# Sample 0's first steps of the self attention made inside the first experts stage

**Profile.** How to read it: one execution, slowest core, us unless ns; L and a number is a source line. 1 busy time by engine, 2 the same in 40 slices (tenths; PEclk the granted TensorE clock), 3 DMA queues, 4 the chain that set the end, 5 groups by cost and what they waited for, 6 DMA issues and landing times. The chain is left out here.

```text
span 1400.4 us, 19205 instructions
## 1 busy us (share of the span) xinstructions
PE 1159.3 (83%) x6788; PEld 743.3 (53%) x6788; DVE 896.7 (64%) x2279; ACT 671.8 (48%) x1057; POOL 339.5 (24%) x311
## 2 busy tenths in 40 slices
PE   5897999975989888898896798887589979796894
PEld 3343788862444444444443365554466767574434
DVE  6744988986778657766743555444367654857646
ACT  3665545541566555564573366666132311433661
POOL 4212200000235324333434223444110000104112
PEclk9996999996799998998998678889779976796995
DMA  6212000007435334333400475330100000002011
GB/s 162 87 24 94 3 1 1 1 1 189 105 113 136 91 93 105 90 91 93 103 1 1 141 203 155 93 103 1 51 0 1 1 15 1 14 1 59 23 24 31
DMA packets 53038, 87.59 MB, mean 63 GB/s; under 512 B 10071, under 2 KB 16351, under 8 KB 52559
## 3 DMA queue, kind: packets, MB, share of 16 engines
q1 hardware_dynamic: 52287, 85.92, 22.8%
q10 hardware_dynamic: 656, 0.44, 0.1%
HBM read 51.59 MB, written 27.49 MB: 56 GB/s over the span
## 5 line engine op out<-in xcount | busy, mean ns | idle before, releaser
L1998 DVE TENSOR_REDUCE s_score_max<-banks 128x1 f32<-128x512 f32 x256 | 166.6, 685 | 88.4 <-PE banks L1657 88.1
L1853 ACT ACTIVATE s_weights<-banks 128x512 f32<-128x512 f32 x256 | 141.1, 595 | 130.1 <-PE banks L1675 129.5
L1657 PE MATMUL banks<-s_k_stack,s_q_stack 96*128 96x512 f32 x256 | 116.9, 467 | 39.9 <-DVE s_score_max L1998 21.6
L1954 POOL TENSOR_TENSOR s_masked<-s_weights,consts 128x512 f32<-128x512 f32 x64 | 82.1, 1283 | 234.6 <-ACT s_weights L1853 234.4
L1675 PE MATMUL banks<-s_q_stack,s_k_stack 104*128 104x512 f32 x256 | 117.4, 465 | 9.6 <-ACT s_q_stack L1844 4.4
L399 POOL TENSOR_TENSOR rstd<-var_eps,consts 128x4 f32<-128x4 f32 x28 | 29.6, 1057 | 314.4 <-DVE var_eps L391 308.7
L1675 PEld LDWEIGHTS banks<-s_q_stack,s_k_stack 104*128 104x128 f32 x256 | 50.6, 199 | 83.8 <-ACT s_weights L1853 55.6
L1657 PEld LDWEIGHTS banks<-s_k_stack,s_q_stack 96*128 96x128 f32 x256 | 53.6, 210 | 69.4 <-DVE s_score_max L1998 40.5
L1518 POOL TENSOR_TENSOR rstd<-var_eps,consts 128x4 f32<-128x4 f32 x24 | 24.3, 1013 | 270.2 <-DVE var_eps L1510 154.9
L1292 ACT ACTIVATE e_gate_silu<-e_gate_clipped 128x512 f32<-128x512 f32 x64 | 40.4, 631 | 68.8 <-DVE e_gate_clipped L1361 68.8
L1213 PEld LDWEIGHTS banks<-e_w,e_hidden 128*128 128x128 f32 x512 | 66.8, 194 | 8.3 <-issue 1.8
(11 more groups left out here) (420 smaller groups left out, 2993.6 us busy)
## 6 DMA issues: line engine op xcount, KB each, us to landing
s_q_stack<-qk_scratch SPq DMA_DIRECT2D x48, 256.0 KB, 4.0
s_k_stack<-qk_scratch SPq DMA_DIRECT2D x48, 256.0 KB, 6.3
w_q_stack<-qk_scratch SPq DMA_DIRECT2D x48, 256.0 KB, 4.3
qk_scratch<-w_q_parts SPq DMA_DIRECT2D x32, 256.0 KB, 2.4
qk_scratch<-normT_hi SPq DMA_DIRECT2D x26, 256.0 KB, 2.0
qk_scratch<-normT_lo SPq DMA_DIRECT2D x26, 256.0 KB, 2.3
L0x_q_stack<-L0x_q_parts SPq DMA_DIRECT2D x48, 64.0 KB, 2.0
qk_scratch<-s_weights SPq DMA_DIRECT2D x12, 256.0 KB, 3.6
```

The lines of the kernel that those rows point to most:

```text
L1657: pe.matmul(bank, qs[0:STK, n % 3, lane, t * P:t * P + P], ks[0:STK, n % 3, lane, :], start=True, stop=True)\
L1853: a.activation(weights(i)[:, lane, :], bank, ACT.Exp, scale=scale).then_inc(b.A.free, 1)
L1954: g.tensor_tensor(pm[:, i % 2, :, :], weights(i)[:, :, kt * P:(kt + 1) * P], core.K("mask").unsqueeze(1).to_broadcast([P, 4, P]), ALU.mult ...
L1998: v.tensor_reduce(mx[:, n % 2, t, lane:lane + 1], bank, AX, ALU.max).then_inc(b.D.free, 1)
```

**Old kernel.**

| | before |
|---|---|
| time, median of 3 runs | 1405.45 us |
| lowest, highest | 1400.27, 1405.88 us |
| profiled execution: its time, its span | 1402.14 us, 1400.4 us |
| busy TensorE (PE) | 1159.3 us (83%) |
| busy VectorE (DVE) | 896.7 us (64%) |
| busy ScalarE (ACT) | 671.8 us (48%) |
| busy GpSimd (POOL) | 339.5 us (24%) |

**Task.**

```python
x = x + tanh(g_ffn[0]) * experts(layernorm(x))       # 8 experts, top 2
# second block, on layernorm(x):
x = _ln(xx, ln1_g, ln1_b)                            # xx = layernorm(x)
...
def _mha(x, y, ...):                                 # H = 16 heads of D = 32
    xn = _ln(x, lnx_g, lnx_b)
    yn = _ln(y, lny_g, lny_b)
    q = einsum('bsc,hcd->bhsd', xn, wq)
    k = einsum('btc,hcd->bhtd', yn, wk)
    v = einsum('btc,hcd->bhtd', yn, wv)
    a = softmax(einsum('bhsd,bhtd->bhst', q, k) * D ** (-0.5), axis=-1)
    a = a * mask                                     # causal, after the softmax
    ...
```

**Patch.** The experts stage gets, between its units, the following for sample 0: both norms of the self attention (VectorE at units 28, 31, 33 and 36, the power on GpSimd), the turn (TensorE at 39, ScalarE at 39, VectorE at 40), the four projections of steps 0 and 1 (TensorE and ScalarE at 43, 46, 49 and 52, VectorE one unit later), and the eight writes of their parts to the scratch in HBM. The self attention stage no longer makes these. Its queue issues the reads of steps 0 and 1 first and the writes of step 2 behind them; TensorE begins with the projections of step 2, and then makes the values. The second half of sample 1's outer norm (`inner(1)`) moves on VectorE from before the maxima of step 0 to behind them. The other lines of the diff count the semaphores one lower, and take out waits for writes that are no longer in the stage.

```diff
 block_experts0, tensor
+            def turn_inner():
+                pe.wait_ge(s_xn, 1)
+                bank = b.S.fill(pe, "inner")
+                for i in range(NT):
+                    mm = pe.transpose(bank[:, i * P:(i + 1) * P], core.n[:, i, :], core.K("ident"))
+                mm.then_inc(b.S.full, 1)
+
+            def project(item):
+                m, kind = item
+                b.S.done(pe, "inner")
+                bank = b.S.fill(pe, ("proj", item))
+                product(pe, core, bank, ("a1q", "a1k")[kind], 0, m * P, m * P + P).then_inc(b.S.full, 1)
...
+                if j == 39:
+                    turn_inner()
+                if j in (43, 46, 49, 52):
+                    project(items[(j - 43) // 3])
                 down(j - 3)
...
 block_experts0, scalar
+                if j == 39:
+                    bank = b.S.read(a, "inner")
+                    a.activation(core.nh[:, 0, :], bank, ACT.Copy).then_inc(s_xhi, 1)
+                if j in (43, 46, 49, 52):
+                    m, kind = items[(j - 43) // 3]
+                    bank = b.S.read(a, ("proj", (m, kind)))
+                    k = 4 * kind + m
+                    a.activation(parts[:, m, kind, 0, :].bitcast(F32R), bank, ACT.Identity, bias=core.bias[:, k:k + 1])\
+                        .then_inc(s_phi, 1)
...
 block_experts0, gpsimd
+            outer.gpsimd(g, 0)
+            inner.gpsimd(g, 0)
...
 block_experts0, vector
+            def project(n):
+                m, kind = items[n]
+                bank = b.S.read(v, ("proj", (m, kind)))
+                v.wait_ge(s_phi, n + 1)
+                k = 4 * kind + m
+                v.scalar_tensor_tensor(parts[:, m, kind, 1, :].bitcast(F32R), bank, core.bias[:, k:k + 1],
+                                       parts[:, m, kind, 0, :], ALU.add, ALU.subtract).then_inc(b.S.free, 1)
...
+                if j == 28:
+                    v.wait_ge(s_x0, 1)
+                    outer.vector(v, 0, core.toks(core.x, 0))
+                if j == 31:
+                    outer.gains(v, ch, 0, acc(0), core.toks(core.x, 0), "ln1").then_inc(s_x1, 1)
+                if j == 33:
+                    v.wait_ge(s_x1, 1)
+                    inner.vector(v, 0, acc(0))
+                if j == 36:
+                    inner.apply(v, 0, core.toks(core.n, 0), acc(0)).then_inc(s_xn, 1)
+                if j == 40:
+                    bank = b.S.read(v, "inner")
+                    v.wait_ge(s_xhi, 1)
+                    v.tensor_tensor(core.nl[:, 0, :], bank, f32(core.nh[:, 0, :]), ALU.subtract).then_inc(b.S.free, 1)
+                if j in (44, 47, 50, 53):
+                    project((j - 44) // 3)
...
 block_experts0, sync
+            for m, kind in items:
+                b.S.done(sp, ("proj", (m, kind)))
+                for part in range(2):
+                    sp.dma_start(core.qkd[0, kind, m, part], parts[:, m, kind, part, :]).then_inc(s_qk, 16)
+            sp.wait_ge(s_qk, 16 * 8)
...
 block_self, tensor
-            turn(0)
-            for n in range(2):
-                for kind in range(2):
-                    project(n, kind)
+            for kind in range(2):
+                project(2, kind)
             for kt in range(NT):
                 project_values(0, kt)
-            for kind in range(2):
-                project(2, kind)
...
 block_self, scalar
             fill_key_ones(a, core, ks, "self").then_inc(s_ones, 1)
-            hi(0)
-            for n in range(3):
-                for kind in range(2):
-                    project(n, kind)
+            for kind in range(2):
+                project(2, kind)
...
 block_self, vector
-            outer.vector(v, 0, x(0))
-            inner(0)
-            inner_stats(0)
-            norm.apply(v, 0, xn, x1(0)).then_inc(s_n, 1)
-            lo(0)
-            for n in range(2):
-                for kind in range(2):
-                    project(n, kind)
+            for kind in range(2):
+                project(2, kind)
             for kt in range(NT):
                 project_values(0, kt)
-            for kind in range(2):
-                project(2, kind)
             outer.vector(v, 1, x(1))
-            inner(1)
             for piece in everything(0):
                 largest(piece)
             negate(0)
+            inner(1)
             for piece in everything(1)[:8]:
                 largest(piece)
...
 block_self, sync
-            write(0)
-            write(1)
             read(0)
+            read(1)
             write(2)
-            read(1)
             read(2)
```

More of the change, by code:

```diff
@@ L1147, in block_experts0 @@
         part = sb("combine_part", [P, HALF * NT, E0])
+        parts = sb("q_parts", [P, 2, 2, 2, T])
+        outer = Moments(b, "outer", 0, True)
+        inner = Moments(b, "inner", 1)
+        s_x0 = b.sem("x_first")
+        s_x1 = b.sem("x_inner")
+        s_xn = b.sem("x_inner_norm")
+        s_xhi = b.sem("x_inner_hi")
+        s_phi = b.sem("proj_hi")
+        s_qk = b.sem("q_out")
+        items = [(m, kind) for m in range(2) for kind in range(2)]
         lead = Lead(b, "lead", core.x, [b.D, b.D, b.S, b.S])
@@ L1400, in finish @@
                 x = core.toks(core.x, u)
-                v.scalar_tensor_tensor(x, acc(u), core.tg[:, 4:5], x, ALU.mult, ALU.add)
+                ins = v.scalar_tensor_tensor(x, acc(u), core.tg[:, 4:5], x, ALU.mult, ALU.add)
+                if u == 0:
+                    ins.then_inc(s_x0, 1)
+            def project(n):
[5 more added lines that the diff above has]
+                                       parts[:, m, kind, 0, :], ALU.add, ALU.subtract).then_inc(b.S.free, 1)
             lead.vector_stats(v, 0)
@@ L1480, with __init__ @@
 class Moments:
-    def __init__(self, b, name, slot, twice=False):
-        self.core, self.twice = b.core, twice
+    def __init__(self, b, name, slot, twice=False, ahead=0):
+        self.core, self.twice, self.ahead = b.core, twice, ahead
         self.at = slice(NT * slot, NT * slot + NT)
@@ L1503, in vector @@
         ins.then_inc(self.s_st, 1)
-        v.wait_ge(self.s_st, u + 1)
+        v.wait_ge(self.s_st, u + 1 - self.ahead)
         for i in range(NT):
@@ L1507, in vector @@
         ins.then_inc(self.s_mv, 1)
-        v.wait_ge(self.s_mv, u + 1)
+        v.wait_ge(self.s_mv, u + 1 - self.ahead)
         if self.twice:
@@ L1516, in gpsimd @@
         c = self.core
-        g.wait_ge(self.s_var, u + 1)
+        g.wait_ge(self.s_var, u + 1 - self.ahead)
         g.tensor_tensor(c.rstd[:, self.at], c.ve[:, self.at], c.K("half", 0, NT), ALU.pow).then_inc(self.s_rstd, 1)
     def apply(self, v, u, dst, src):
-        v.wait_ge(self.s_rstd, u + 1)
+        v.wait_ge(self.s_rstd, u + 1 - self.ahead)
         for i in range(NT):
@@ L1559, in block_self @@
         nh, nl, th, tl = core.nh4[:, 0, :], core.nl4[:, 0, :], core.nh4[:, 1, :], core.nl4[:, 1, :]
-        outer = Moments(b, "outer", 0, True)
-        norm = Moments(b, "norm", 1)
+        outer = Moments(b, "outer", 0, True, ahead=1)
+        norm = Moments(b, "norm", 1, ahead=1)
         tail = Moments(b, "tail", 2)
@@ L1628, in written @@
             for kind in kinds:
-                eng.wait_ge(s_out[kind][n % 2], 32 * (n // 2 + 1))
+                if n >= 2:
+                    eng.wait_ge(s_out[kind][n % 2], 32 * (n // 2))
         value_units = (5, 7, 8, 9)
@@ L1636, in block_self @@
         Q = Ring([core.psum[:, 4, :], core.psum[:, 6, :]], b.sem("Q_full"), b.sem("Q_free"))
-        def turn_ring(u):
-            return b.R if u else Q
         def pieces(i):
@@ L1706, in turn @@
             def turn(u):
-                pe.wait_ge(s_n, u + 1)
-                bank = turn_ring(u).fill(pe, ("turn", u))
+                pe.wait_ge(s_n, u)
+                bank = b.R.fill(pe, ("turn", u))
                 for i in range(NT):
                     mm = pe.transpose(bank[:, i * P:(i + 1) * P], xn[:, i, :], core.K("ident"))
-                mm.then_inc(turn_ring(u).full, 1)
+                mm.then_inc(b.R.full, 1)
             def three(out, first, second, stop=True):
@@ L1720, in project @@
                 w = ("a1q", "a1k")[kind]
-                turn_ring(u).done(pe, ("turn", u))
+                if u:
+                    b.R.done(pe, ("turn", u))
                 bank = proj_ring(n).fill(pe, item(n, kind))
@@ L1830, in hi @@
             def hi(u):
-                bank = turn_ring(u).read(a, ("turn", u))
+                bank = b.R.read(a, ("turn", u))
                 a.activation(nh, bank, ACT.Copy).then_inc(s_hi, 1)
@@ L1849, in exps @@
                     slot_free(a, place(i))
-                    if i < 3:
+                    if i == 2:
                         written(a, i)
@@ L1915, in biases @@
             def biases(u):
-                g.wait_ge(s_n, u + 1)
+                if u:
+                    g.wait_ge(s_n, u)
                 if u >= 2:
@@ L1943, in side @@
                     biases(u)
-            outer.gpsimd(g, 0)
```

(11 more changed lines are left out.)

**Predicted.** Bounds: nothing overlaps at the self attention's start, and TensorE and VectorE are nearly full in the experts. Gain 18.2 less cost 7.7 is 10.5 us, from 1405.45 some 1394; from the profiled 1402.14, 1393 us, range 1385 to 1402.

**Outcome.** The edit saved 0.6% of the run time.

The changed kernel took 1390.78 us (median of 19 runs, 1385.58 to 1405.13) against 1402.51 us (19 runs, 1394.13 to 1407.96) before: a ratio of 0.994, 95% interval 0.9919 to 0.996, so 0.6% or 8.4 us faster (5.6 to 11.4). The difference of the medians alone is 11.7 us. The one profiled execution lies at the slow end of its kernel's runs, 1405.13 us with a span of 1403.4 us; before it was 1402.14 us. So the two spans say nothing on the gain, and the stages have to be compared one by one.

The account below looks back on a forecast made before the run.

Parts of the forecast that it names:

- The gain: Start of the self attention: first maximum of a score 19.1 us earlier, 0.9 given back, so 18.2 us gained.
- the trip of the reads: Start of the self attention: 10.48 us from the reads' issue to the first maximum, giving 320.5 if issued at 310.06.
- the work behind the fill: After ScalarE's fill ends at 315.56: step 2's projections, then VectorE's rests, values and norm statistics; first maximum at 322.2.
- The half norm: Sample 1's norm, second half, in the score pass: some 2.3 us, partly hidden by a 1.41 us wait, 0.9 back.
- The cost: Experts stage: VectorE gets 9.92 us of new work with 2.22 us free, so 7.7 us of growth.
- TensorE's part: Experts stage: TensorE's share of the new work is smaller than VectorE's and lies under it.
- The way to slower: Experts: VectorE's lumps stall TensorE and its clock drops; 9.9 and 12 us lost against 18.2, about 1409; slower 0.04.

Follow-up runs that it names:

- the changed kernel's second trace: The changed kernel run once more with no edit, against the kernel before: 1393.19 us against 1400.96, ratio 0.9948 (0.9918 to 0.9977).

**Why the prediction was right, and which of its steps were off.**

**Main cause.** The kernel is faster because the serial start of the self attention was cut: with the norms, the turn, two steps' projections and their trip through HBM already made, the first maximum of a score comes 13.35 us after the stage's start and not 31.2. That is 17.9 us, and 17.2 at the first masked unit. (A masked unit is one of the stage's 64 products with the causal mask; the turn is the transposition of the normalised tile.) It is paid for with a longer experts stage, 6.7 to 7.2 us in the four traces with all of the new work, because TensorE and VectorE had next to no free time there. With the extra work in the experts but the old start kept, the kernel took 1.0036 of the time before (1.0011 to 1.0062); with the short start but without the extra work, two steps working on zeros in its place, 0.9905 (0.9876 to 0.9934); with both 0.994 (0.9919 to 0.996). 13.3 us gained less 5.0 paid is 8.3, beside 8.4 us measured; the closeness is luck, as each of the two is known to some 4 us. The prediction said 10.5 us less, 1393 us; measured were 1390.78, and by the ratio 8.4 us less. (1405.45 less 10.5 is 1394.95, some 1395 and not the 1394 that the prediction gave; its forecast hardly moves by it.)

**The gain, predicted 18.2 us: right to 1 us, its parts slightly off.** The prediction had the first maximum 12.1 us after the stage's start, behind ScalarE's fill of the key rows (5.5 us). It came at 13.35. That the fill, not the trip of the reads, sets the new start was right: with the fill put behind the two projections the first maximum came at 9.5 us, and TensorE then waited 2.14 us for the read. What the prediction didn't have is a wait on TensorE: the last two value blocks had to wait for PSUM banks (3.77 us) and were then made at half clock, and VectorE stood 1.14 and 0.59 us for them. That is 1.73 us, and only 1.2 are missing, because the work behind the fill was put 0.5 us too long. The clock in the stage's first 15 us was granted at 0.62 of full speed. The Trainium skill, page "TensorE: Matmul & The Clock Gate", section "What's actually happening", says that the default state is the throttled one and activity releases it. The trace agrees: a mean of 0.62 means that this start ran mostly at the lower of the two levels, 1.2 GHz. The half norm moved into the score pass was put at 0.9 us; the lead at the next step's first maximum was 17.15 after 17.87 at the first, so the lead shrank by 0.7. Had it stayed ahead of the first maximum, the rows put that maximum some 3.5 us later, an estimate that no run tried.

**What carries the gain.** Both halves of the moved work do. With the norms and the turn alone moved, the first maximum came 8.3 us earlier although they had taken 11.3 us of the old start, because the 5.5 us fill had run beside them and then stood alone. The other 9.6 us came with the projections, the transfers and that new place of the half norm. On the trip itself: with the fill out of the way, 9.0 us passed from the first read's issue to the first score, which then waited for the reads. The Trainium skill, page "DMA: Bandwidth & Descriptors", section "Anatomy of one DMA", fits a transfer as about 2.0 us plus its bytes at 436 GB/s, for transfers issued from GpSimd; for the six reads of 256 KB of one step, as one transfer, that would be an estimate of 5.6 us. The measurement, with six reads issued one after another and the next step's six behind them, is longer, and it decides.

**The cost, predicted 7.7 us: the size was right, the step behind it wrong.** The prediction took VectorE's 9.92 us of new work less 2.22 us free, and said that TensorE's part lies under that. It doesn't. With TensorE's part alone put in, nothing on VectorE, the experts stage grew by 3.4 us: a unit with a projection took 2.98 us and one without 2.28. VectorE set the growth only in the norms. There the two are seen to change places, busy time over the same 28 us in the kernel before and then in the changed one:

```profile
core 0: us, PE busy (x) PEld busy (x) DVE busy (x) ACT busy (x) POOL busy (x), PEclk, DMA share, GB/s
228.00:256.00 28.00, 28.00 (x172) 24.77 (x171) 26.78 (x62) 15.35 (x26) 0.00 (x0) 1.00 0.00 1
```

```profile
228.00:256.00 28.00, 24.65 (x151) 21.04 (x150) 27.81 (x76) 13.24 (x22) 2.12 (x2) 1.00 0.00 1
```

TensorE falls from 28.00 to 24.65 while VectorE is full, 27.81: 3.35 us lost, which is the growth that the norms leave. VectorE's new pieces cost less than they are long, as its work for two units takes 4.23 us when it runs without a pause and TensorE's pace is 4.56 for two: each pair gives 0.33 us back. A further 1 us goes with the turn and some 2.8 with the projections, where TensorE is the full engine again. Two errors cancelled, too much put down to VectorE and nothing to TensorE, so that the size came out right is luck.

**The way to slower, clock dips in the experts.** It didn't come: the granted clock was 1.00 from 200 to 300 us in the changed kernel, and the dip to 0.72 at 194 us was there before.

**What the prediction didn't have.** In the last units and the end of the self attention 5.7 us of the lead are gone: in the changed kernel's second trace the lead was 17.9 us at the 59th masked unit, 16.7 at the last and 12.2 at the stage's end. From the last masked unit on, the same instructions take 34.0 to 34.3 us in four kernels at a clock of 0.80, and 38.5 to 38.7 in four traces at 0.67. In all four long traces the clock fell earlier beside the same work, by 0.7 to 1.1 us: from 2.7 to 3.35 us after the start of the last masked unit it stood at 0.50 in them and still at 1.00 in the four short ones (read at 740.20 to 741.10 us in the changed kernel and 750.00 to 750.90 in the one before). And only the long ones had one more stretch at 0.50 some 21 us ahead of that unit (716.3 to 719.7 in the changed kernel), beside which the lead went from 17.9 to 16.7. The four long ones are those in which all of the new work is in the experts, though the code of the end is the same in all. What ties the two together isn't settled; no run tried it, and each kernel but the changed one was traced once.

The run times speak against a loss that every execution has. By the two stages of its traces, the others taken as equal, the changed kernel should gain 4.9 and 5.4 us; over its runs it gained 8.4 (5.6 to 11.4). With the new work but the old start the two stages were 11.0 us longer, and the kernel 5.0 slower (1.5 to 8.7); with the norms and the turn alone moved they were 7.7 us shorter, and the kernel 0.8 faster (4.1 faster to 2.5 slower). So the shortfall from 17.2 - 7.0 = 10.2 to 8.4 us can't be put down to that end: the interval holds 10.2 as well, and how often the long end comes isn't known.

**What to carry to other kernels.**

A serial start behind a barrier is worth moving even into a stage whose engines are full: 17.9 us of waiting were bought for 7 us of growth, because most of the start was not work but one engine after another and a trip through HBM. Price the growth by each engine in turn, piece by piece: in the full TensorE stream here three matmuls cost 0.70 us, all of their pace, and VectorE's new pieces cost what its slack until the next one didn't give back. And before counting the gain look for what had run in the shadow of the moved chain, here ScalarE's fill: it is the next bound, and moving it behind the projections gave another 3.85 us at the first maximum (one run, so its gain in time isn't shown).

**What the runs showed of the hardware that was not expected.**

- The same sequence of instructions at the end of the self attention took 34.0 us at a granted clock of 0.80 in one kernel and 38.5 us at 0.67 in another. The two traces of the changed kernel, which entered the stage 3.9 us apart, agree on it to 0.1 us. From 2.7 to 3.35 us after the start of the last masked unit the clock stood at 0.50 in all four traces with the long end and at 1.00 in all four with the short one, with TensorE idle in all eight and the same work ahead of it.
- The changed kernel's runs are spread over 1385.58 to 1405.13 us, 1.4%, and go with the mean granted clock: the fastest had 0.88, the slowest 0.863. A change of half a per cent isn't read from two spans; the stages' own marks repeated to 0.4 us (the experts stage 191.33 and 190.97, the first maximum 13.35 and 13.34).
